# Key and query convolutions read straight from PSUM for all sequences, in a fused long-convolution and routed-FFN layer on one core

## The chip, the cores and the metric

One core of a Trainium2 chip. The metric is the device time of one execution in microseconds (us), lower is better. The core has five engines with queues of their own: TensorE (PE, matmuls and transposes, weight loads as PEld), VectorE (DVE), ScalarE (ACT), GpSimd (POOL) and SyncE (SP, which issues the DMAs). They meet only at semaphores: an instruction waits until a counter has reached a number, and the instruction behind it on the same engine waits with it.

## What is computed

Eight sequences of 256 positions and 256 channels go through a layer of two halves, all in fp32. The reference, cut to what matters here:

```python
q, k, v = (einsum('blh,eh->ble', u, W) + b for W, b in ((Wq, bq), (Wk, bk), (Wv, bv)))   # then channels first
q = dwconv(q, convq_w) + convq_b     # causal, 3 taps per channel, zeros ahead of position 0
k = dwconv(k, convk_w) + convk_b
kv = k * v
y = irfft(rfft(kv, 2 * L) * rfft(ssm_kernel, 2 * L))[..., :L]      # long causal convolution
y = (y + kv * D_skip) * q
x1 = layernorm(u + y @ Wo.T + bo)
# feed-forward half: the upper half of the rows by router score is weighted by sigmoid(score)
x  = layernorm(x1 + routed(gelu(x1 @ w1 + b1) @ w2 + b2))
```

The part that the change touches is the depthwise convolution of q and k: `y[l] = w2 x[l] + w1 x[l-1] + w0 x[l-2]`, per channel, where x is the projection with its bias and is zero ahead of position 0. So a bias that is added to the whole row must not count at the two positions that lie ahead of the row.

## The kernel before

Channels lie on the 128 partitions, in two tiles (`e` = 0, 1), positions along the free dimension. Fp32 products run as three fp32r matmuls (hi x hi, hi x lo, lo x hi); ACT rounds an operand to its hi part and DVE or POOL subtracts to get the lo part (h_lo, u_lo, z_lo, y_lo, kvT_lo, x1T_lo).

The work is software-pipelined by hand. Each engine has a list of its own, `body(i)`, called pass i below (i = 0 to 7): in pass i the kernel does the projections, convolutions, kv and forward transform of sequence i+2, the inverse transform, gate (y2) and output projection of sequence i+1, and the feed-forward half of sequence i. Passes 0 to 5 have all three parts (`front`), passes 6 and 7 are the drain. Sequences 0 and 1 (`FILL` = 2) get their projections and convolutions ahead of the loop. The order within a pass is the order of the calls in `body` of each engine.

PSUM is eight banks of 128 x 512 fp32: `KPS` (bank 5), `VPS` (4) and `QPS` (6) take the projections, `HID` is four banks for the four pairs of hidden tiles of the feed-forward half (hidden groups 0 to 3), `FFN` two banks for its output, `X`, `Y`, `YT` the transforms. `HID` borrows banks of others, here banks 5 and 6 for groups 0 and 3, so a hidden group waits until the bank's former reader is done (`hidden_bank`, L461 to L468).

The convolutions come in two forms:

- For sequences 0 and 1 ACT makes the first tap straight from PSUM (`first_tap`, L609), with a bias that holds the sum over all three taps; DVE adds the other two taps by `shifted` (L789), `acc += w * bank` with the bank's columns shifted; and `mend_edge` (L802), a 128x4 subtraction on DVE, takes the bias back at the two positions where a tap reached ahead of the row. `make_kv` and `gate_y` wait for `edged` there.
- For sequences 2 to 7 ACT copies K (and later in the pass Q) with its bias to `pad`, a tile in SBUF with two zero columns ahead (`evacuate`, L588), then makes the last tap from `pad` (`last_tap`, L597); DVE adds the other two taps from `pad` (`conv`, L776). No edge fix is needed.

On DVE a pass runs: x1T_lo, z (two), z_lo (two), `moments2` of the sequence before, K taps (four), kv (two), `route` (two score products that write `junk`), `gate_y` (y2), y_lo, kvT_lo, Q taps (four), residual1 with its moments, six filter products, gate, residual2 (two, r2). On ACT: evacuate K, x1T_hi, last tap K, z_hi (two), evacuate Q, gelu of groups 0 to 3 with the copy of y in the middle, y_hi, kvT_hi, u_hi, last tap Q, then the normalizations. On POOL: rstd and shift of the second norm, the four h_lo, u_lo, rstd and shift of the first norm, two adds of filter products, and `x_f` + bo. On PE: project K, transpose x1, project V and Q, hidden groups 0 and 1, inverse transform, hidden groups 2 and 3, transposes of y and kv, down product, attention out, forward transform, down product. The semaphore `evacuated` counts ACT's copies to `pad`, `conv_step` DVE's taps, `r2_ready` the tiles of residual2, `gelu_done` the hidden groups through gelu.

Of the kernel before, what the change touches and what calls it, by code (L numbers as in the profile page):

```python
# [40 lines left out]
def program(nc, uT, u, wqkvT, woT, w1, w2, ssmT, drow, bo_in, b2, cols_in, rw_in, tables_in, out):  # L41
# [4 lines left out]
    with ctx:  # L46
# [47 lines left out]
        pad = sb("pad", [P, 2, KD, PAD + L])  # L94
# [42 lines left out]
        HID = [bank[5], bank[0], bank[1], bank[6]]  # L137
# [27 lines left out]
        evacuated, tapped = sem("evacuated"), sem("tapped")  # L165
# [25 lines left out]
        started = [(u_hi_done, FILL), (u_lo_done, FILL), (evacuated, 4 * FILL), (kvT_lo_done, FILL),  # L191
# [100 lines left out]
        def _(pe):  # L292
# [41 lines left out]
            def project(s, which=range(3)):  # L334

                for m in which:
# [4 lines left out]
                    if m == 1:  # L341
                        pe.wait_ge(kvT_hi_done, s)
                        pe.wait_ge(kvT_lo_done, s)
                    elif s == FILL:
                        pe.wait_ge(conv_step[m // 2], 4 * s)
                    else:
                        pe.wait_ge(evacuated, 4 * (s - 1) + 2 + m)
# [113 lines left out]
            def hidden_bank(s, g, mid, front):  # L461
# [3 lines left out]
                if g in (0, 3) and front:  # L465
                    pe.wait_ge(evacuated, 4 * (s + 2) + (2 if g == 0 else 4))
                elif g in (1, 2) and mid:
                    pe.wait_ge(mul_done, 2 * (s + 1) + 2)  # L468
# [112 lines left out]
        def _(act):  # L581
# [6 lines left out]
            def evacuate(s, m):  # L588

                act.wait_ge(qkv_ready, 3 * s + 2 * m + 1)  # L590
                after(act, conv_step[m], 4 * s)
                for e in range(KD):
                    bcol = (C_BK, C_BQ)[m] + e
                    act.activation(pad[:, m, e, PAD:], (KPS, QPS)[m][:, e, :], ACT.Identity,
                                   bias=cols[:, bcol:bcol + 1]).then_inc(evacuated, 1)

            def last_tap(s, m):  # L597

                if m == 0:
                    after(act, kv_ready, 2 * s)  # L600
                else:
                    after(act, y2_ready, s)
                for e in range(KD):
                    act.wait_ge(evacuated, 4 * s + 2 * m + e + 1)
                    wcol, bcol = (C_KW, C_QW)[m] + 2 * KD + e, (C_CKB, C_CQB)[m] + e
                    act.activation(acc[:, m, e, :], pad[:, m, e, PAD:], ACT.Identity, bias=cols[:, bcol:bcol + 1],
                                   scale=cols[:, wcol:wcol + 1]).then_inc(tapped, 1)

# [93 lines left out]
            def body(i, mid=True, front=True, load=True, first=False):  # L702
                if front:
                    evacuate(i + 2, 0)
                split_x1T(i)
                if front:
                    last_tap(i + 2, 0)
# [3 lines left out]
                if front:  # L711
                    evacuate(i + 2, 1)
# [16 lines left out]
                if front:  # L729
                    last_tap(i + 2, 1)  # L730
# [7 lines left out]
            act.wait_ge(zeroed, 4)  # L738
# [36 lines left out]
        def _(dve):  # L775
            def conv(s, m, taps=(1, 0), tiles=range(KD)):  # L776

                for tap in taps:
                    for e in tiles:
                        if tap == 1:  # L780
                            dve.wait_ge(tapped, 4 * s + 2 * m + e + 1)
                        else:
                            dve.wait_ge(conv_step[m], 4 * s + e + 1)
                        wcol = (C_KW, C_QW)[m] + tap * KD + e
                        a = acc[:, m, e, :]
                        dve.scalar_tensor_tensor(out=a, in0=pad[:, m, e, tap:tap + L], scalar=cols[:, wcol:wcol + 1],  # L786
                                                 in1=a, op0=ALU.mult, op1=ALU.add).then_inc(conv_step[m], 1)

# [36 lines left out]
            def make_kv(s):  # L825

                if s >= FILL:
                    dve.wait_ge(qkv_ready, 3 * s + 2)
                after(dve, kvT_ready, s)
                for e in range(KD):  # L830
                    if s < FILL:
# [380 lines left out]
```

## Time and profile before

| | |
|---|---|
| median of 3 runs | 205.93 us (205.34 to 209.98) |
| the profiled execution, its own time | 206.16 us |
| its span, first to last instruction | 204.10 us |
| busy in the span: PE, DVE, ACT, POOL | 188.4, 173.9, 124.9, 117.2 us |
| granted TensorE clock | 1.00 throughout |

The profile is of one execution. A busy time is the sum of an engine's instruction times; instructions of one engine can overlap by their pipelines, so four taps of 0.47 us each can take less than four times 0.47 from start to end. In a timeline consecutive instructions of a line are merged into one row (x4), with the start of the first and the time from there to the end of the last; in square brackets stands how long the engine was idle before it and whose event ended that.

### The profile page before, as it was taken

The numbers are of one execution on the slowest core, as the hardware profiler recorded it, in microseconds if no ns is written. First come the engines' busy times: TensorE is split into PE (matmuls) and PEld (weight loads), VectorE is DVE, ScalarE is ACT, GpSimd is POOL, SyncE is SP. The second block draws the span as 40 slices with busy tenths as digits, with TensorE's granted clock in tenths as the row PEclk, the third lists the DMA queues.
The fourth block names the chain that finished last, engine by engine and source line by source line (L and its number), as shares of the span: only waits on it lengthen the run. The fifth ranks groups of instructions, "written<-read, shape, count | busy, mean of one in ns | idle before, by whom it ended". The sixth has DMA issues, their size and how long they took to land.

```text
span 204.1 us, 4229 instructions
## 1 busy us (share of the span) xinstructions
PE 188.4 (92%) x1444; PEld 180.1 (88%) x1444; DVE 173.9 (85%) x377; ACT 124.9 (61%) x285; POOL 117.2 (57%) x120
## 2 busy tenths in 40 slices
PE   5999888977899999999999999999999999999990
PEld 5778667977899999998999999999999989898990
DVE  0369989998999989998999899998999899747853
ACT  2347477575447982699269945797279923961700
POOL 1176947999563883559272947296446635571211
PEclk9999999999999999999999999999999999999999
DMA  3994003000030004000220004000300030010101
GB/s 125 294 422 153 0 3 104 2 3 0 0 103 3 0 5 148 8 3 2 63 94 0 0 5 154 0 3 0 103 5 2 0 106 0 0 50 5 50 1 53
DMA packets 7131, 10.56 MB, mean 52 GB/s; under 512 B 708, under 2 KB 5063, under 8 KB 6855
## 3 DMA queue, kind: packets, MB, share of 16 engines
q1 hardware_dynamic: 7110, 10.31, 14.8%
q8 instruction: 11, 0.18, 0.4%
q14 instruction: 10, 0.07, 0.1%
HBM read 8.21 MB, written 2.10 MB: 51 GB/s over the span
## 4 chain that ended last, share of the span: by engine, by line
DVE 51%; issue 18%; PE 15%; DMA 6%; ACT 6%; POOL 1%; SPq 1%; DVEq 1%; POOLq 0%; ACTq 0%
DVE acc L786 10%; DMA out<-r 4%; DVE z_lo L871 4%; DVE z L865 4%; PE bank L327 4%; DVE MG L851 3%; DVE r L908 2%; DVE MA L854 2%; DVE junk L923 2%; DVE MB L853 2%; DVE gate L930 2%; DVE MB L854 2%; DVE stats L894 2%; DVE kvT_lo L844 2%; ACT y_hi L649 2%
## 5 line engine op out<-in xcount | busy, mean ns | idle before, releaser
L1097 POOL TENSOR_TENSOR rstd<-var_eps,mhalf 128x2 f32<-128x2 f32 x15 | 11.8, 789 | 56.7 <-DVE var_eps L902 56.7
L1090 POOL TENSOR_TENSOR h_lo<-h_f,h_hi 128x512 fp32r<-128x512 f32 x28 | 39.3, 1433 | 0.0
L674 ACT ACTIVATE h_f<-bank,cols 128x256 f32<-128x256 f32 x64 | 31.4, 498 | 3.5 <-PE bank L458 3.4
L454 PE MATMUL bank<-x1T_hi,w_hi 128*128 128x256 f32 x128 | 32.9, 282 | 0.5 <-ACT x1T_hi L664 0.5
L455 PE MATMUL bank<-x1T_hi,w_lo 128*128 128x256 f32 x128 | 32.7, 280 | 0.0
L501 PE MATMUL bank<-w_hi,h_hi 128*128 128x256 f32 x128 | 32.2, 286 | 0.4 <-ACT h_hi L676 0.4
L502 PE MATMUL bank<-w_lo,h_hi 128*128 128x256 f32 x128 | 31.5, 283 | 0.0
L676 ACT ACTIVATE h_hi<-bank,cols 128x256 fp32r<-128x256 f32 x56 | 28.5, 509 | 0.0
L786 DVE SCALAR_TENSOR_TENSOR acc<-pad,cols,acc 128x256 f32<-128x256 f32 x48 | 25.2, 584 | 0.0
L454 PEld LDWEIGHTS bank<-x1T_hi,w_hi 128*128 128x128 f32 x128 | 24.1, 188 | 0.9 <-ACT x1T_hi L664 0.9
L501 PEld LDWEIGHTS bank<-w_hi,h_hi 128*128 128x128 f32 x128 | 24.1, 189 | 0.8 <-ACT h_hi L676 0.6
L652 ACT ACTIVATE x<-r,shift,rstd 128x256 f32<-128x256 f32 x14 | 7.7, 594 | 27.8 <-POOL shift L1099 27.8
L458 PE MATMUL bank<-x1T_lo,w_hi 128*128 128x256 f32 x128 | 24.2, 280 | 0.0
L455 PEld LDWEIGHTS bank<-x1T_hi,w_lo 128*128 128x128 f32 x128 | 24.1, 188 | 0.0
L502 PEld LDWEIGHTS bank<-w_lo,h_hi 128*128 128x128 f32 x128 | 24.1, 188 | 0.0
L510 PE MATMUL bank<-w_hi,h_lo 128*128 128x256 f32 x128 | 19.8, 287 | 1.3 <-POOL h_lo L1090 1.2
L301 PE MATMUL bank<-u_hi,wqkv_hi 128*128 128x256 f32 x72 | 19.4, 292 | 0.0
L510 PEld LDWEIGHTS bank<-w_hi,h_lo 128*128 128x128 f32 x128 | 16.9, 188 | 2.8 <-POOL h_lo L1090 2.8
L458 PEld LDWEIGHTS bank<-x1T_lo,w_hi 128*128 128x128 f32 x128 | 19.0, 188 | 0.0
L301 PE MATMUL bank<-u_hi,wqkv_lo 128*128 128x256 f32 x72 | 18.7, 282 | 0.0
L639 ACT ACTIVATE z_hi<-z 128x512 fp32r<-128x512 f32 x14 | 8.7, 634 | 12.2 <-DVE z L865 12.2
L888 DVE TENSOR_TENSOR y_lo<-y,y_hi 128x512 fp32r<-128x512 f32 x7 | 10.6, 1509 | 4.9 <-ACT y_hi L649 4.9
(129 smaller groups left out, 531.8 us busy)
## 6 DMA issues: line engine op xcount, KB each, us to landing
x_f<-u_in SPq DMA_DIRECT2D x8, 256.0 KB, 3.0
w_f<-w_in SPq DMA_DIRECT2D x2, 1024.0 KB, 8.3
u_f<-uT_in SPq DMA_DIRECT2D x7, 256.0 KB, 3.6
out<-r SPq DMA_DIRECT2D x7, 256.0 KB, 3.1
wqkv_f<-wqkvT_in SPq DMA_DIRECT2D x3, 256.0 KB, 3.6
tables<-tables_in SPq DMA_DIRECT2D x1, 320.0 KB, 3.9
ssm<-ssmT_in SPq DMA_DIRECT2D x1, 256.0 KB
h_f<-uT_in SPq DMA_DIRECT2D x1, 256.0 KB, 5.6
```

The lines of the kernel that those rows point to most:

```text
L301: pe.matmul(out_ap, a, b, start=n == 0, stop=False)
L454: pe.matmul(HID[g][:, j, :], w1_hi[:, fs[k]], x1T_hi[:, k, :], start=k == 0, stop=False)
L455: pe.matmul(HID[g][:, j, :], w1_lo[:, fs[k]], x1T_hi[:, k, :], start=False, stop=False)
L458: last = pe.matmul(HID[g][:, j, :], w1_hi[:, fs[k]], x1T_lo[:, k, :], start=False, stop=k == KD - 1)
L501: pe.matmul(FFN[t][:, 0, :], h_hi[:, f, ts], w2_hi[:, fs], start=f == 0, stop=False)
L502: pe.matmul(FFN[t][:, 0, :], h_hi[:, f, ts], w2_lo[:, fs], start=False, stop=False)
L510: pe.matmul(FFN[t][:, 0, :], h_lo[:, f, ts], w2_hi[:, f * D:(f + 1) * D], start=False, stop=False)
L674: last = act.activation(h_f[:, g, j, :], HID[g][:, j, :], ACT.Gelu_apprx_tanh, bias=bias)
L676: last = act.activation(h_hi[:, f, :], HID[g][:, j, :], ACT.Gelu_apprx_tanh, bias=bias)
L786: dve.scalar_tensor_tensor(out=a, in0=pad[:, m, e, tap:tap + L], scalar=cols[:, wcol:wcol + 1], in1=a, op0=ALU.mult, op1=ALU.add).then_inc ...
L1090: pool.tensor_tensor(h_lo[:, 2 * g:2 * g + 2, :], h_f[:, g, :, :], h_hi[:, 2 * g:2 * g + 2, :], ALU.subtract).then_inc(h_lo_done, 1)
L1097: pool.tensor_tensor(rstd[n][:, :], var_eps[n][:, :], mhalf[:, :], ALU.pow).then_inc(rstd_done[n], 1)
```

## The change

`pad`, `evacuate`, `last_tap` and `conv` go. Sequences 2 to 7 are handled as 0 and 1 were: `first_tap` on ACT and `shifted` on DVE read the projection in PSUM, and `mend_edge` follows each. K and Q therefore stay in their banks until DVE's last tap, and the banks change hands: hidden group 0 moves from bank 5 to bank 7 (which the first down product also uses), group 3 from bank 6 to bank 5, and bank 6 holds Q alone.

```diff
-        HID = [bank[5], bank[0], bank[1], bank[6]]
+        HID = [bank[7], bank[0], bank[1], bank[5]]
         FFN = [bank[7], bank[2]]
...
# PE, project(s)
-                    elif s == FILL:
+                    else:
                         pe.wait_ge(conv_step[m // 2], 4 * s)
-                    else:
-                        pe.wait_ge(evacuated, 4 * (s - 1) + 2 + m)
+                        if m == 0 and s > FILL:
+                            pe.wait_ge(gelu_done, NG * (s - FILL))
...
# PE, hidden_bank(s, g)
-                if g in (0, 3) and front:
-                    pe.wait_ge(evacuated, 4 * (s + 2) + (2 if g == 0 else 4))
+                if g == 0:
+                    pe.wait_ge(r2_ready, 2 * s + 1)
+                elif g == 3 and front:
+                    pe.wait_ge(conv_step[0], 4 * (s + 2) + 4)
                 elif g in (1, 2) and mid:
                     pe.wait_ge(mul_done, 2 * (s + 1) + 2)
...
# ACT, body(i)
                 if front:
-                    evacuate(i + 2, 0)
+                    first_tap(i + 2, 0)
                 split_x1T(i)
-                if front:
-                    last_tap(i + 2, 0)
                 if mid:
                     split_z(i + 1, 0)
                     split_z(i + 1, 1)
-                if front:
-                    evacuate(i + 2, 1)
...
                 if front:
-                    last_tap(i + 2, 1)
+                    first_tap(i + 2, 1)
...
# DVE, make_kv(s) and gate_y(s): the wait for edged holds for every s
-                if s < FILL:
-                    dve.wait_ge(edged[1], s + 1)
+                dve.wait_ge(edged[1], s + 1)
...
# DVE, body(i)
-                    conv(i + 2, 0)
+                    shifted(i + 2, 0)
+                    mend_edge(i + 2, 0)
                     make_kv(i + 2)
...
                     split_kvT(i + 2)
-                    conv(i + 2, 1)
+                    shifted(i + 2, 1)
+                    mend_edge(i + 2, 1)
...
# POOL, start
-            pool.memset(pad[:, :, :, 0:PAD], 0.0).then_inc(zeroed, 1)
```

How the instructions move is shown at three places. First DVE, in a pass, from the variance of the second norm to the score products. Before, the taps read `pad`:

```order
L902 TENSOR_SCALAR var_eps<-mean_var 128x2
L786 SCALAR_TENSOR_TENSOR acc<-pad,cols,acc 128x256 [waits tapped] x2
L786 SCALAR_TENSOR_TENSOR acc<-pad,cols,acc 128x256 [waits conv_step_k] x2
L838 SCALAR_TENSOR_TENSOR kv<-bank,cols,acc 128x256 [waits conv_step_k,kvT_ready,qkv_ready]
L838 SCALAR_TENSOR_TENSOR kv<-bank,cols,acc 128x256 [waits conv_step_k]
L923 SCALAR_TENSOR_TENSOR junk,score<-x_1,rw 128x256 [waits x1_ready,score_ready,tanh_done,ld_rw]
```

The same place of DVE now (line numbers of the changed file):

```order
L861 TENSOR_SCALAR var_eps<-mean_var 128x2
L762 SCALAR_TENSOR_TENSOR acc<-bank,cols,acc 128x255 [waits tapped] x2
L762 SCALAR_TENSOR_TENSOR acc<-bank,cols,acc 128x254 [waits conv_step_k] x2
L769 TENSOR_TENSOR acc<-acc,edge 128x2x2 [waits conv_step_k]
L798 SCALAR_TENSOR_TENSOR kv<-bank,cols,acc 128x256 [waits edged_k,conv_step_k,qkv_ready,kvT_ready]
L882 SCALAR_TENSOR_TENSOR junk,score<-x_1,rw 128x256 [waits x1_ready,score_ready,tanh_done,ld_rw]
```

The taps read the bank, the edge fix stands between them and kv, and kv waits for it (`edged_k`); the Q taps get a fix behind them in the same way. Second ACT, at the end of the gelus of a pass, from the last gelu to the gate's tanh. Before:

```order
L676 ACTIVATE h_hi<-bank,cols 128x256
L649 ACTIVATE y_hi<-y 128x512 [waits att_ready,y2_ready]
L634 ACTIVATE kvT_hi<-bank 128x512 [waits X_ready,kvT_ready]
L586 ACTIVATE u_hi<-u_f 128x512 [waits qkv_ready,ld_u]
L606 ACTIVATE acc<-pad,cols 128x256 [waits evacuated,y2_ready]
L682 ACTIVATE gate_t<-score,half_rb 128x2 [waits gate_ready,score_ready]
```

Now, at the same place of ACT:

```order
L656 ACTIVATE h_hi<-bank,cols 128x256
L629 ACTIVATE y_hi<-y 128x512 [waits att_ready,y2_ready]
L614 ACTIVATE kvT_hi<-bank 128x512 [waits X_ready,kvT_ready]
L587 ACTIVATE u_hi<-u_f 128x512 [waits qkv_ready,ld_u]
L603 ACTIVATE acc<-bank,tap_bias,cols 128x256 [waits qkv_ready,y2_ready]
L662 ACTIVATE gate_t<-score,half_rb 128x2 [waits gate_ready,score_ready]
```

The Q tap keeps its place; it reads the bank and not `pad`. Third PE, in pass 6, from the transposes of x1 (the first row) to hidden groups 0 and 1. Before:

```order
L446 MATMUL bank<-tables,x_0 128x128 [waits x1_ready]
L311 MATMUL bank<-sel_f 128x128 x2
L454 MATMUL bank<-x1T_hi,w_hi 128x256 [waits x1T_hi_done]
L455 MATMUL bank<-x1T_hi,w_lo 128x256
L454 MATMUL bank<-x1T_hi,w_hi 128x256 [waits mul_done]
```

Now, at the same place of PE:

```order
L445 MATMUL bank<-tables,x_0 128x128 [waits x1_ready]
L310 MATMUL bank<-sel_f 128x128 x2
L453 MATMUL bank<-x1T_hi,w_hi 128x256 [waits r2_ready,x1T_hi_done]
L454 MATMUL bank<-x1T_hi,w_lo 128x256
L453 MATMUL bank<-x1T_hi,w_hi 128x256 [waits mul_done]
```

No matmul moves; group 0 has got a wait for residual2 of the sequence before. In passes 0 to 5 that wait stands in the place of one for ACT's evacuation.

## Rows read from the trace of the kernel before

**Rows 1.** Stretch of pass 3: start:end, length, busy PE, PEld, DVE, ACT, POOL
```profile
104.67:126.50 21.83, 21.80 (x185) 21.59 (x184) 20.67 (x46) 15.49 (x38) 13.26 (x14) 1.00 0.11 38
```

**Rows 2.** Waits of DVE and PEld, 105 to 127 us: total, times, longest
```profile
DVE y_lo L888 <- ACT y_hi L649: 0.7, 1, 0.7
...
PEld bank L510 <- POOL h_lo L1090: 0.2, 1, 0.2
```

**Rows 3.** Timeline of DVE in pass 3: start, length, engine, line, instruction
```profile
110.82 1.67 DVE L786 SCALAR_TENSOR_TENSOR acc<-pad,cols,acc 128x256 f32<-128x256 f32 x4
112.40 0.87 DVE L838 SCALAR_TENSOR_TENSOR kv<-bank,cols,acc 128x256 f32<-128x256 f32 x2
...
116.66 1.65 DVE L888 TENSOR_TENSOR y_lo<-y,y_hi 128x512 fp32r<-128x512 f32 x1 [0.70 <-ACT y_hi L649]
...
118.83 2.10 DVE L786 SCALAR_TENSOR_TENSOR acc<-pad,cols,acc 128x256 f32<-128x256 f32 x4
120.85 0.68 DVE L908 TENSOR_TENSOR r<-bank,x_f 128x512 f32<-128x512 f32 x1
```

**Rows 4.** Timeline of POOL in pass 3
```profile
110.99 0.87 POOL L1097 TENSOR_TENSOR rstd<-var_eps,mhalf 128x2 f32<-128x2 f32 x1 [4.15 <-DVE var_eps L902]
...
112.10 5.65 POOL L1090 TENSOR_TENSOR h_lo<-h_f,h_hi 128x512 fp32r<-128x512 f32 x4
117.72 1.74 POOL L1071 TENSOR_TENSOR u_lo<-u_f,u_hi 128x512 fp32r<-128x512 f32 x1
```

**Rows 5.** Timeline of DVE, then of POOL, ahead of the loop (sequence 1)
```profile
23.05 1.64 DVE L799 SCALAR_TENSOR_TENSOR acc<-bank,cols,acc 128x255 f32<-128x255 f32 x4
24.61 0.97 DVE L806 TENSOR_TENSOR acc<-acc,edge 128x4 f32<-128x4 f32 x1
...
28.95 0.15 DVE L806 TENSOR_TENSOR acc<-acc,edge 128x4 f32<-128x4 f32 x1
...
23.07 2.50 POOL L1103 TENSOR_TENSOR w_lo<-w_f,w_hi 128x512 fp32r<-128x512 f32 x2
```

**Rows 6.** Timeline of ACT: a pair of first taps, then pass 3
```profile
26.33 1.02 ACT L623 ACTIVATE acc<-bank,tap_bias,cols 128x256 f32<-128x256 f32 x2
...
115.99 0.63 ACT L649 ACTIVATE y_hi<-y 128x512 fp32r<-128x512 f32 x1
...
117.53 1.08 ACT L606 ACTIVATE acc<-pad,cols 128x256 f32<-128x256 f32 x2
```

**Rows 7.** Timelines of pass 0: DVE, POOL, PE
```profile
42.13 4.69 DVE L786 SCALAR_TENSOR_TENSOR acc<-pad,cols,acc 128x256 f32<-128x256 f32 x4
...
55.14 0.68 DVE L908 TENSOR_TENSOR r<-bank,x_f 128x512 f32<-128x512 f32 x1
...
46.50 5.55 POOL L1090 TENSOR_TENSOR h_lo<-h_f,h_hi 128x512 fp32r<-128x512 f32 x4
...
52.10 0.50 PE L510 MATMUL bank<-w_hi,h_lo 128*128 128x256 f32 x2 [0.73 <-POOL h_lo L1090]
...
53.76 0.40 PE L305 MATMUL bank<-wo_hi,y_lo 128*128 128x256 f32 x2
```

**Rows 8.** Timelines of pass 3 (DVE, PE) and pass 6 (PE, DVE, ACT)
```profile
105.51 0.88 DVE L937 SCALAR_TENSOR_TENSOR r<-bank,gate,x 128x256 f32<-128x256 f32 x2
...
107.01 0.28 PE L454 MATMUL bank<-x1T_hi,w_hi 128*128 128x256 f32 x1
...
112.68 0.28 PE L454 MATMUL bank<-x1T_hi,w_hi 128*128 128x256 f32 x1
...
169.66 0.39 PE L454 MATMUL bank<-x1T_hi,w_hi 128*128 128x256 f32 x1 [0.24 <-ACT x1T_hi L664]
...
176.62 0.38 PE L501 MATMUL bank<-w_hi,h_hi 128*128 128x256 f32 x1 [0.43 <-ACT h_hi L676]
...
170.51 0.88 DVE L937 SCALAR_TENSOR_TENSOR r<-bank,gate,x 128x256 f32<-128x256 f32 x2
...
176.41 0.64 ACT L644 ACTIVATE y<-bank 128x512 f32<-128x512 f32 x1
```

More of the change, by code:

```diff
@@ L93, in program @@
         x_f = sb("x_f", [P, NT, D])
-        pad = sb("pad", [P, 2, KD, PAD + L])
         acc = sb("acc", [P, 2, KD, L])
@@ L164, in program @@
         qkv_ready = sem("qkv_ready")
-        evacuated, tapped = sem("evacuated"), sem("tapped")
+        tapped = sem("tapped")
         conv_step = [sem("conv_step_k"), sem("conv_step_q")]
@@ L188, in program @@
         shift_done = [sem("shift1_done"), sem("shift2_done")]
-        started = [(u_hi_done, FILL), (u_lo_done, FILL), (evacuated, 4 * FILL), (kvT_lo_done, FILL),
+        started = [(u_hi_done, FILL), (u_lo_done, FILL), (kvT_lo_done, FILL),
                    (z_hi_done, 2), (z_lo_done, 2), (y2_hi_done, 1), (y2_lo_done, 1), (r2_ready, 2), (score_ready, 2), (h_lo_done, NG), (ffn_ready, 2), (gate_ready, 1), (tanh_done, 1),
@@ L586, in split_u @@
                 act.activation(u_hi[:, :, :], u_f[:, :, :], ACT.Copy).then_inc(u_hi_done, 1)
[L588 to L607, printed above, removed]
             def first_tap(s, m):
@@ L735, in body @@
                     norm1(i + 1)
-            act.wait_ge(zeroed, 4)
+            act.wait_ge(zeroed, 3)
             act.activation(gate_t[:, :], mhalf[:, :], ACT.Gelu_apprx_tanh)
@@ L775, in _ @@
         def _(dve):
[L776 to L787, printed above, removed]
             def shifted(s, m, taps=(1, 0)):
@@ L825, in make_kv @@
             def make_kv(s):
-                if s >= FILL:
-                    dve.wait_ge(qkv_ready, 3 * s + 2)
                 after(dve, kvT_ready, s)
                 for e in range(KD):
-                    if s < FILL:
-                        if s == e == 0:
-                            dve.wait_ge(half_ready, 2)
-                        else:
-                            dve.wait_ge(qkv_ready, 3 * s + 2)
-                        dve.wait_ge(edged[0], s + 1)
+                    if s == e == 0:
+                        dve.wait_ge(half_ready, 2)
+                    else:
+                        dve.wait_ge(qkv_ready, 3 * s + 2)
+                    dve.wait_ge(edged[0], s + 1)
                     dve.wait_ge(conv_step[0], 4 * s + 3 + e)
@@ L876, in gate_y @@
                 dve.wait_ge(conv_step[1], 4 * s + 4)
-                if s < FILL:
-                    dve.wait_ge(edged[1], s + 1)
+                dve.wait_ge(edged[1], s + 1)
                 if s == 1:
```

## The prediction

> **What bounds the kernel now.** I read the busy times per stretch first, then the waits, then the timelines of VectorE (DVE), GpSimd (POOL) and ScalarE (ACT) over one pass, and TensorE (PE) last. A pass is one turn of the loop `body(i)`; pass 3 stands for passes 1 to 5, which repeat every 21.8 us. In it PE is busy 21.80 of 21.83 us and DVE 20.67, ACT only 15.49 [rows 1]. So PE and DVE are both nearly full, and the question is which leads. In the waits of that stretch DVE waits for no matmul: what it waits for is its own round trip through ACT (it makes y2, ACT rounds it to y_hi, 0.7 us) [rows 2]. PE's weight loads on the other hand wait 0.2 us for h_lo of POOL, and POOL's work starts when DVE's variance arrives, after 4.15 us of idling [rows 2, 4]. DVE drives POOL, and POOL holds PE by a little: DVE is the loop, with PE some 0.3 us behind it. What lengthens DVE's pass counts almost whole; what shortens it gives at most those 0.3 us per pass.
>
> The second thing to see is when a DVE instruction is slow. The four K taps that read `pad` take 1.67 us beside a mostly idle POOL [rows 3, 4]; the four Q taps take 2.10, and the first of them lies beside u_lo of POOL, which runs to 119.46 [rows 3, 4]. y_lo takes 1.65 us and ends at 118.31, just after the four h_lo of POOL end at 117.75 [rows 3, 4]. The taps of sequence 1, which read PSUM already, took 1.64 for four although POOL was subtracting weights all along (23.07 to 25.57); the edge fix behind them, 128x4 elements, then took 0.97 and ended at 25.58, as POOL's instructions ended; with POOL idle the same fix took 0.15 [rows 5]. So a DVE instruction with both tensor inputs in SBUF stands until POOL's running instruction ends, and one with an input in PSUM doesn't.
>
> **The change, part by part.** The sum is made against the profiled execution, 206.16 us (a span of 204.10 and 2.06 around it); the median of the runs, 205.93, lies 0.23 lower.
>
> *ACT.* Per pass eight activations become four. I cost that at nothing: ACT is idle for 6.3 us of a pass [rows 1], and y_hi can't start before DVE has made y2. But the two Q taps that stay are the last link in a row: y_hi, kvT_hi, u_hi, taps.
>
> *DVE, the taps.* Eight per pass before and after. Four from PSUM cost 1.64, four from SBUF 1.67 [rows 3, 5], so reading PSUM is free here. Bounds: the K side gains 0.03, the Q side up to 2.10 - 1.64 = 0.46. A rule speaks against this part: the Trainium skill, VectorE: DVE Perf Modes, section "Rules for kernel authors", advises to copy PSUM to SBUF first "if you'll do many ops", and its section on the TRN2 errata gives a fixed term of 120 cycles for a PSUM source against 58 for SBUF. By that, as an estimate from the page, eight taps a pass would cost 8 x 62 cycles, 0.5 us, and six passes 3.1 us more. The two rows of four taps show no such difference, so it gets no chance of its own.
>
> *DVE, the edge fix and the phase against POOL.* One fix is added behind the K taps and one behind the Q taps; kv waits for the first. Counted from the first K tap, C = 110.82, in pass 3 before: kv at +1.58, y_lo at +5.84, the Q taps at +8.01, residual1 at +10.03 [rows 3]. Now afterwards. POOL's rstd starts at +0.17 and takes 0.87 beside the K taps [rows 4]; without them some 0.7, so h_lo starts at about +1.1 instead of 112.10, which is +1.28, and isn't blocked by the taps. Two weight subtractions of that size took 2.50 [rows 5], 1.25 each, so the first h_lo runs to +2.35. The fix is issued at +1.56 (four taps at 0.39) and stands until +2.35; kv starts at +2.5, the first score product (`junk`) would at +3.3 and stands until the second h_lo ends at +3.65; 0.39 of work (256 columns, as a tap), the third h_lo to +5.25, the second score product to +5.6. y2 is done at +6.3; before, ACT took it at 115.99 = +5.17 [rows 6]. y_lo is better off: POOL's fourth h_lo ends at +6.85, before y_hi is ready at +7.0, so y_lo takes 0.6 instead of 1.65 and kvT_lo ends at +8.25. Now ACT binds: y_hi starts at +6.35, the Q taps start 1.54 later as they do before (115.99 to 117.53) and take 1.02, as the pair that reads PSUM did [rows 6]: +8.95. The four taps of DVE run from there to +10.5, the fix finds POOL idle (0.07), and residual1 starts at +10.58. Against +10.03 that is 0.55 us per pass later. Bounds for this item: -0.46 (the fix free, the Q side's gain kept) and +1.1 (the fix held 0.8 and nothing given back by y_lo). I take +0.55, as the row of the blocked fix is the nearest. Passes 1 to 5: 5 x 0.55 = +2.75.
>
> *Pass 0.* Here the K taps take 4.69 us, one POOL instruction between each [rows 7]. From PSUM they take 1.6 and end at 43.70; the fix then stands for what is left of a POOL instruction, at most 1.25 [rows 5], I take 0.9, so kv starts near 44.7 and no longer near 46.8. But PE doesn't get it: POOL's h_lo started at 46.50 behind other work, and that gains some 0.5 where the taps no longer come between; with two score products (0.39 each) and y_lo (0.6) now ahead of or between the four (1.25 each at most), the last ends by 46.0 + 0.8 + 0.6 + 5.0 = 52.4 at the latest, I take 52.1, as before (46.50 + 5.55); PE waited for it to 52.10 [rows 7] and does so still. Attention out therefore ends at 54.16 as before (53.76 + 0.40), and residual1, ready on DVE's side, starts at 54.2 instead of 55.14 [rows 7]: -0.94. Bounds 0 and -2.1.
>
> *Waits of PE.* Hidden group 3 now waits for the last K tap of DVE instead of ACT's evacuation of Q. In pass 3 it starts at 112.68 [rows 8] and the last tap ends at about 112.5: 0.2 us of room, and the taps don't move. If PE runs up to it, it waits there and no longer at h_lo; queued behind it on PE are the transposes and the down products, and ACT's last gelu waits for it, with 0.8 us of room before POOL's fourth h_lo at +5.6. Cost 0; without that cover it is the second rival. Hidden group 0 now waits for residual2 of the sequence before: free in passes 1 to 5, where residual2 of the first tile ended at about 106.0 and group 0 started at 107.01 [rows 8]. In pass 6 nothing projects ahead of it: PE starts group 0 at 169.66, and residual2 ends at 170.99 (170.51 + 0.48) [rows 8]: 1.35 late. Queued behind are all hidden groups and the inverse transform. Of the 1.35, PE has 0.43 in its wait for h_hi at 176.62 and ACT some more: the inverse would end at 177.05 - 0.27 = 176.8 where it was 175.5, so y is copied at 177.05 instead of 176.41 [rows 8]; the transposes behind start 0.56 later, and through y2 and attention out that reaches the end: +0.56 (bounds 0 and 1.35).
>
> *Rest.* One memset less on POOL at the start lies beside the first loads; the new waits of the K and Q projections (the last gelu, the last Q tap of the pass before) are satisfied about ten matmul groups earlier. Cost 0.
>
> Sum: -0.94 + 2.75 + 0.56 = +2.37; 206.16 + 2.37 = 208.5, and against the median 208.3. I take 208.4, 1.1% slower.
>
> **The rivals.**
> *Not slower.* Place: the edge fix and POOL's phase. If POOL's instructions fall so that the fix and the score products stand no longer than before, the 0.55 is gone and pass 0's gain stays: 206.16 - 0.94 + 0.56 = 205.8. For it: the score products stood before too, and y_lo is certain to gain. Against it: the first h_lo is in flight 0.45 us before the fix in every pass, since both hang on the same variance.
> *Much slower.* Place: the last K tap that hidden group 3 waits for. If PE comes late enough that the last gelu ends after +5.6, POOL's fourth h_lo moves behind y_hi, y_lo stands for it as it does now (1.65), and the second fix stands for u_lo: +1.1 per pass, 206.16 - 0.94 + 5.5 + 0.56 = 211.3. It decides from 0.8 us of lateness on; before, PE is about 0.1 from its bound.
> *Faster.* DVE keeps the Q side's 0.46, its fixes cost nothing, and PE's 0.3 per pass and 1.6 of pass 0 come through: 206.16 - 1.6 - 5 x 0.28 + 0.56 = 203.7. Against it: PE's own stream fills 21.80 of 21.83 us.
>
> **How the numbers follow.** Forecast 0.52, not slower 0.28, much slower 0.14, faster 0.06. About 2% (4.1 us) is what a measurement of this kernel tells from no change. Much slower lies beyond it with most of its weight, the forecast with a little where the bound of +1.1 is neared: slower 0.13; faster 0.03 (the last rival's tail); within 2% 0.84. The range leaves out the faster rival and the far end of the slow one: 204.8 to 211.0.
>
> **What would show it.** The profile afterwards should show the edge fix at some 0.8 us in the K place and 0.1 in the Q place, eight taps at about 0.47 each with no slow ones in pass 0, y_lo at 0.7, Q taps of DVE waiting for ACT, a pass of about 22.4 us, PE waiting for a K tap or h_lo in each pass and for residual2 by over 1 us in pass 6. If the pass stays at 21.8 or below, the phase argument is wrong; if PE's waits for residual2 show up in passes 1 to 5, or its wait for the K taps exceeds 0.8, the slow rival is right.

## The result, and the profile after

The changed kernel is a little faster, not slower: over the undisturbed runs of the first comparison its time is 0.9885 of that before (95% interval 0.9845 to 0.9925), and in a second comparison with many more runs of before 0.9931 (0.9886 to 0.9977). The profiled execution took 203.87 us, with a span of 201.4 against 204.1. I had predicted 208.4.

Of the 2.7 us between the two spans half is not the change's. The four K taps of pass 0 began at 42.13 before [rows 7] and at 40.77 after, and ahead of the loop the code is the same but for one memset. A second trace of each kernel (the first experiments below) put them at 42.22 and 42.06; what sets this start is read in the last section. Those two traces are compared here; each stretch is read from the starts of VectorE's (DVE's) instructions in the timeline.

| stretch of the span (us) | before, again | after, again | difference | predicted |
|---|---|---|---|---|
| start to first K tap of pass 0 | 42.22 | 42.06 | -0.16 | 0 |
| first K tap to residual1 of pass 0 | 13.03 | 11.82 | -1.21 | -0.94 |
| residual1 of pass 0 to that of pass 5 | 108.93 | 108.12 | -0.81 | +2.75 |
| residual1 of pass 5 to the end | 40.02 | 40.70 | +0.68 | +0.56 |
| span | 204.2 | 202.7 | -1.5 | +2.4 |

Two steps hold and the third has the wrong sign. Where passes 1 to 5 should have grown, they shrank as a whole: from one residual1 to the next they differ by +0.13, -0.51, -0.26, -0.25 and +0.08 us. All of it lies in one part of a pass. From residual1 of pass 3 to the first K tap of pass 4 every trace of this case has 11.78 to 11.81 us, so what a steady pass gains or loses lies between its first K tap and its residual1. The stretch of pass 3 after, to be held against [rows 1] (start:end, length, busy PE, PEld, DVE, ACT, POOL):

```profile
101.67:123.22 21.55, 21.55 (x186) 21.55 (x183) 19.75 (x47) 13.98 (x33) 12.30 (x14) 1.00 0.14 39
```

A pass is 21.55 us where it was 21.83. The waits of the kernel after, 102 to 123 us, beside [rows 2]:

```profile
ACT z_hi L619 <- DVE z L825: 1.6, 1, 1.6
ACT acc L603 <- PE bank L304: 1.2, 1, 1.2
ACT h_f L654 <- PE bank L457: 1.1, 2, 0.8
DVE y_lo L847 <- ACT y_hi L629: 1.0, 1, 1.0
...
POOL h_lo L1051 <- ACT h_hi L656: 0.8, 2, 0.6
```

The direction has turned. Before, TensorE's (PE's) weight loads waited for h_lo of GpSimd (POOL). Now no row has PE waiting: ScalarE's (ACT's) gelu waits for PE's hidden group, POOL waits for that gelu, and DVE for ACT. PE leads. The timeline of DVE in pass 3 after, beside [rows 3]:

```profile
107.88 1.65 DVE L762 SCALAR_TENSOR_TENSOR acc<-bank,cols,acc 128x255 f32<-128x255 f32 x4
109.44 0.84 DVE L769 TENSOR_TENSOR acc<-acc,edge 128x4 f32<-128x4 f32 x1
110.49 0.88 DVE L798 SCALAR_TENSOR_TENSOR kv<-bank,cols,acc 128x256 f32<-128x256 f32 x2 [0.21 <-DVE acc L769]
111.28 0.52 DVE L882 SCALAR_TENSOR_TENSOR junk<-x,rw 128x256 f32<-128x256 f32 x1
...
111.84 0.42 DVE L882 SCALAR_TENSOR_TENSOR junk<-x,rw 128x256 f32<-128x256 f32 x1
...
112.36 0.69 DVE L842 TENSOR_TENSOR y<-bank,acc 128x512 f32<-128x512 f32 x1
114.09 1.36 DVE L847 TENSOR_TENSOR y_lo<-y,y_hi 128x512 fp32r<-128x512 f32 x1 [1.03 <-ACT y_hi L629]
...
116.01 1.65 DVE L762 SCALAR_TENSOR_TENSOR acc<-bank,cols,acc 128x255 f32<-128x255 f32 x4
117.58 0.16 DVE L769 TENSOR_TENSOR acc<-acc,edge 128x4 f32<-128x4 f32 x1
117.65 0.68 DVE L867 TENSOR_TENSOR r<-bank,x_f 128x512 f32<-128x512 f32 x1
```

And POOL in the same pass, beside [rows 4]:

```profile
108.97 2.55 POOL L1051 TENSOR_TENSOR h_lo<-h_f,h_hi 128x512 fp32r<-128x512 f32 x2
112.16 1.28 POOL L1051 TENSOR_TENSOR h_lo<-h_f,h_hi 128x512 fp32r<-128x512 f32 x1 [0.64 <-ACT h_hi L656]
113.61 1.29 POOL L1051 TENSOR_TENSOR h_lo<-h_f,h_hi 128x512 fp32r<-128x512 f32 x1 [0.17 <-ACT h_hi L656]
```

The edge fix behind the K taps stands 0.84 us, and kv starts 2.61 after the first tap: as predicted. Then the two part. The four h_lo were to follow back to back, as before; instead POOL idles 0.64 us after the second, because ACT's third gelu isn't there yet, and the score products (`junk`) fall about that gap: 0.52 and 0.42 us, where the second took 1.38 before (113.96 in that trace). K taps to residual1 is 9.77 us: 10.03 before, 10.58 forecast.

In pass 0 the K taps take 1.64 us and residual1 comes 11.82 after their start, against 13.01 [rows 7] (DVE after):

```profile
40.77 1.64 DVE L762 SCALAR_TENSOR_TENSOR acc<-bank,cols,acc 128x255 f32<-128x255 f32 x4
42.33 0.93 DVE L769 TENSOR_TENSOR acc<-acc,edge 128x4 f32<-128x4 f32 x1
...
52.59 0.69 DVE L867 TENSOR_TENSOR r<-bank,x_f 128x512 f32<-128x512 f32 x1 [0.93 <-issue]
```

In pass 6 hidden group 0 waits for residual2, as predicted, beside [rows 8] (PE, then DVE, after):

```profile
167.78 0.36 PE L453 MATMUL bank<-x1T_hi,w_hi 128*128 128x256 f32 x1 [1.68 <-DVE r L896]
...
167.15 0.88 DVE L896 SCALAR_TENSOR_TENSOR r<-bank,gate,x 128x256 f32<-128x256 f32 x2
```

### The profile page after: what moved, and what is told of

Same layout as the page of the kernel before. It is cut to its first block, busy times and chain, and to the rows that moved or that the text cites. A ratio compares the mean times of both kernels' runs of the same rounds, so it can differ in the third digit from the quotient of the medians.

```text
span 201.4 us, 4217 instructions
## 1 busy us (share of the span) xinstructions
PE 184.9 (92%) x1444; PEld 178.3 (89%) x1444; DVE 167.5 (83%) x389; ACT 115.7 (57%) x261; POOL 111.4 (55%) x119
## 4 chain that ended last, share of the span: by engine, by line
PE 66%; DVE 12%; POOL 8%; issue 6%; DMA 2%; ACT 2%; SPq 1%; POOLq 0%; DVEq 0%; ACTq 0%
PE bank L300 15%; PE bank L304 8%; PE bank L453 7%; PE bank L454 6%; PE bank L457 6%; PE bank L502 5%; PE bank L503 5%; PE bank L511 5%; POOL w_lo L1064 3%; POOL h_lo L1051 2%; DMA ssm<-ssmT_in 2%; DVE acc L762 2%; PE bank L445 1%; PE bank L425 1%; DVE MG L811 1%
## 5 line engine op out<-in xcount | busy, mean ns | idle before, releaser
L1058 POOL TENSOR_TENSOR rstd<-var_eps,mhalf 128x2 f32<-128x2 f32 x15 | 11.0, 735 | 54.9 <-DVE var_eps L861 54.9
L1051 POOL TENSOR_TENSOR h_lo<-h_f,h_hi 128x512 fp32r<-128x512 f32 x28 | 36.5, 1317 | 5.3 <-ACT h_hi L656 5.3
L654 ACT ACTIVATE h_f<-bank,cols 128x256 f32<-128x256 f32 x64 | 30.6, 485 | 9.2 <-PE bank L457 9.0
L762 DVE SCALAR_TENSOR_TENSOR acc<-bank,cols,acc 128x255 f32<-128x255 f32 (+1 forms) x64 | 26.5, 472 | 1.6 <-ACT acc L603 1.6
L656 ACT ACTIVATE h_hi<-bank,cols 128x256 fp32r<-128x256 f32 x56 | 27.6, 493 | 0.0
L603 ACT ACTIVATE acc<-bank,tap_bias,cols 128x256 f32<-128x256 f32 x32 | 16.7, 582 | 12.3 <-PE bank L304 6.4
L511 PE MATMUL bank<-w_hi,h_lo 128*128 128x256 f32 x128 | 18.4, 284 | 1.7 <-POOL h_lo L1051 1.7
```

The lines of the kernel that those rows point to most:

```text
L511: pe.matmul(FFN[t][:, 0, :], h_lo[:, f, ts], w2_hi[:, f * D:(f + 1) * D], start=False, stop=False)
L603: act.activation(acc[:, m, e, :], projected(s, 2 * m, e), ACT.Identity, bias=tap_bias[:, 1 - m, e, 2:3], scale=cols[:, wcol:wcol + 1]).the ...
L654: last = act.activation(h_f[:, g, j, :], HID[g][:, j, :], ACT.Gelu_apprx_tanh, bias=bias)
L656: last = act.activation(h_hi[:, f, :], HID[g][:, j, :], ACT.Gelu_apprx_tanh, bias=bias)
L762: dve.scalar_tensor_tensor(out=a, in0=projected(s, 2 * m, e)[:, 0:L - PAD + tap], scalar=cols[:, wcol:wcol + 1], in1=a, op0=ALU.mult, op1= ...
L1051: pool.tensor_tensor(h_lo[:, 2 * g:2 * g + 2, :], h_f[:, g, :, :], h_hi[:, 2 * g:2 * g + 2, :], ALU.subtract).then_inc(h_lo_done, 1)
```

## The experiments

All are variants of the changed kernel or of the kernel before; "long" and "short" are used of a pass from the fifth experiment on. "Pass" is the distance of one gate of DVE to the next, in passes 2 to 4; residual1 is its start in the span. Where a side goes through `pad`, it has `evacuate`, `last_tap` and `conv` of the kernel before on ACT and DVE, and the diffs show only the calls that change.

| kernel | K taps of pass 0 | residual1, pass 0 | residual1, pass 5 | pass |
|---|---|---|---|---|
| before, again | 42.22 | 55.25 | 164.18 | 21.81 |
| after, again | 42.06 | 53.88 | 162.00 | 21.55 |
| K of pass 0 alone | 42.12 | 54.18 | 163.05 | 21.82 |
| K of all alone | 42.10 | 54.18 | 164.31 | 22.17 to 22.25 |
| Q of all alone | 42.08 | 54.70 | 162.11 | 21.46 to 21.52 |
| all but K of pass 0 | 42.09 | 54.72 | 162.13 | 21.52 |
| after, six products late | 42.15 | 53.98 | 165.57 | 22.01 |

**1. The kernel before, again.** No edit.

> The kernel before, unchanged, for a second trace. Theory 'start is chance': the 1.36 us by which the changed kernel was ahead when its first K taps of the loop began (40.77 against 42.13) don't belong to the change; then this trace has those taps anywhere from 40.5 to 42.2. Theory 'start belongs to the change' (one memset and one semaphore count less ahead of ScalarE's first instructions): the taps begin at 42.0 to 42.3 again. Both: the gate of a pass comes every 21.8 us, TensorE waits for h_lo by 0.2 to 0.3 in a pass.

Taps at 42.22, a pass of 21.81 us, all as in the first trace. Alone it doesn't decide about the start.

**2. The changed kernel, again.** No edit.

> The changed kernel, unchanged. Ratio to before 0.985 to 0.993. 'Start is chance': the first K taps of the loop begin anywhere from 40.5 to 42.2 here too, and the part of the gain that stays whatever the start is some 1.3 us (0.994). 'Start belongs to the change': they begin at 40.6 to 41.0 again and the ratio is 0.988. Both: a pass of 21.55 us with TensorE busy all through.

Taps at 42.06: the early start of the first trace doesn't belong to the change. The pass is 21.55 again. POOL in pass 1, for the experiments on delay below:

```profile
66.91 2.53 POOL L1051 TENSOR_TENSOR h_lo<-h_f,h_hi 128x512 fp32r<-128x512 f32 x2
70.34 1.28 POOL L1051 TENSOR_TENSOR h_lo<-h_f,h_hi 128x512 fp32r<-128x512 f32 x1 [0.90 <-ACT h_hi L656]
```

The gap ahead of the third h_lo is 0.90 us there.

**3. Hidden group 0 in a free bank in passes 6 and 7.** Bank 6 holds Q alone and is done with after pass 5.

```diff
+        def hid(s, g):
+            return bank[6] if g == 0 and s >= 6 else HID[g]
...
-                if g == 0:
+                if g == 0 and front:
                     pe.wait_ge(r2_ready, 2 * s + 1)
+                elif g == 0 and mid:
+                    pe.wait_ge(conv_step[1], 4 * (s + 2))
+                elif g == 0:
+                    pe.wait_ge(gelu_done, NG * (s - 1) + 1)
```

> The changed kernel with hidden group 0 in the free bank of Q in passes 6 and 7, so that it doesn't wait for residual2. If that wait costs what I read from the trace, TensorE's 1.68 us of waiting in pass 6 are gone and the end comes 0.5 to 0.7 us earlier than in the changed kernel (ratio to before some 0.003 lower). If pass 6 is held by ScalarE's gelus or by VectorE in any case, nothing changes (within 0.2 us).

Gate of pass 5 to gate of pass 6 is 13.90 us (172.03 to 185.93), against 14.55 in the changed kernel (168.22 to 182.77) and 13.93 before (170.40 to 184.33): 0.65 back, the whole of it. The granted clock is 0.98 over this trace as a whole, but 1.00 from 168 to 186 us, as in the other two; and experiment 12, with the same bank, has 13.92. PE's waits from 170 to 188 us of this kernel are four, none of them for residual2:

```profile
PE bank L510 <- ACT h_hi L664: 0.4, 1, 0.4
PE bank L449 <- ACT x L640: 0.3, 1, 0.3
PE bank L457 <- ACT x1T_hi L652: 0.2, 1, 0.2
...
```

Its time is 0.988 (0.9826 to 0.9934) of that before, beside 0.9931 of the changed kernel against the same runs. It beats the kernel before, and by this stretch of the trace the changed kernel too; the times alone, with intervals that overlap, don't show the latter.

**4. K of sequence 2 alone from PSUM.** All later K and Q go through `pad` again; the banks stay as in the changed kernel.

```diff
                 if front:
-                    first_tap(i + 2, 0)
+                    if i == 0: first_tap(i + 2, 0)
+                    else: evacuate(i + 2, 0)
...
-                    first_tap(i + 2, 1)
+                    last_tap(i + 2, 1)
```

> Only K of sequence 2 (pass 0) is read from PSUM, all later K and Q go through the padded tile; banks as in the changed kernel. Theory 'lead' (what decides is that VectorE is ahead of TensorE after pass 0, so that the gelus of groups 2 and 3 leave gaps on GpSimd): passes 1 to 5 come every 21.55 us here too, 206.2 - 1.0 - 1.3 + 0.6 = 204.5. Theory 'taps' (in each pass the taps from PSUM are themselves cheaper): passes at 21.8 us, only pass 0 gains: 206.2 - 1.0 + 0.6 = 205.8. The start may move either by 1.4.

K taps to residual1 in pass 0 is 12.06 us, 0.97 less than before: the forecast's -0.94, measured alone. And the pass stays at 21.82. 'Taps' holds, 'lead' falls: the head start of pass 0 doesn't make later passes shorter. The banks have changed hands here as in the changed kernel, so that part of the change does nothing to a steady pass. (The ratio, 1.007 with 1.0029 to 1.0111, holds the wait of pass 6 as well, and in the profiled execution a granted clock of 0.91 from 160 to 180 us.)

**5. DVE late once.** Six products in pass 1, 2.35 us.

```diff
+                if i == 1:
+                    for n in range(6):
+                        dve.scalar_tensor_tensor(out=idle[:, n, :], in0=rw[:, :], scalar=1.0, in1=rw[:, :], op0=ALU.mult, op1=ALU.mult)
                 if not first:
                     moments2(i - 1)
```

> The changed kernel with six extra products of 256 columns on VectorE, once, in pass 1 ahead of the moments (6 x 0.39 = 2.35 us; their result goes nowhere). Theory 'lock' (the state of my prediction exists: once VectorE is late, GpSimd's four h_lo follow back to back, the edge fix and both score products stand, and the pass stays long): K taps to residual1 10.4 to 10.6 us and a pass of 22.0 to 22.2 us in passes 2 to 5, 3.5 to 4.5 us more than the changed kernel at the end. Theory 'rates' (VectorE's own loop is shorter than TensorE's 21.55 us, so it gets ahead again by itself): 9.8 us and 21.55 us again by pass 3 at the latest, 1.5 to 2.4 us more at the end.

'Lock': the pass is 22.01 us in each of passes 2 to 4 after the one delay, and doesn't recover in them; the span is 3.6 us longer than in experiment 2 (206.3 to 202.7; ratio to before 1.0076, 1.0012 to 1.0141). This is the long pass, DVE first, then POOL:

```profile
111.88 1.65 DVE L763 SCALAR_TENSOR_TENSOR acc<-bank,cols,acc 128x255 f32<-128x255 f32 x4
113.45 0.84 DVE L770 TENSOR_TENSOR acc<-acc,edge 128x4 f32<-128x4 f32 x1
114.50 0.88 DVE L799 SCALAR_TENSOR_TENSOR kv<-bank,cols,acc 128x256 f32<-128x256 f32 x2 [0.21 <-DVE acc L770]
115.29 0.51 DVE L883 SCALAR_TENSOR_TENSOR junk<-x,rw 128x256 f32<-128x256 f32 x1
...
115.84 1.39 DVE L883 SCALAR_TENSOR_TENSOR junk<-x,rw 128x256 f32<-128x256 f32 x1
...
117.16 0.68 DVE L843 TENSOR_TENSOR y<-bank,acc 128x512 f32<-128x512 f32 x1
118.54 0.69 DVE L848 TENSOR_TENSOR y_lo<-y,y_hi 128x512 fp32r<-128x512 f32 x1 [0.70 <-ACT y_hi L630]
...
120.45 1.65 DVE L763 SCALAR_TENSOR_TENSOR acc<-bank,cols,acc 128x255 f32<-128x255 f32 x4 [0.62 <-ACT acc L604]
122.02 0.15 DVE L770 TENSOR_TENSOR acc<-acc,edge 128x4 f32<-128x4 f32 x1
122.09 0.69 DVE L868 TENSOR_TENSOR r<-bank,x_f 128x512 f32<-128x512 f32 x1
...
112.98 5.40 POOL L1056 TENSOR_TENSOR h_lo<-h_f,h_hi 128x512 fp32r<-128x512 f32 x4
```

It is the pass of the prediction, item by item: four h_lo without a gap (5.40), a second score product that stands (1.39), y_lo short (0.69), the Q taps waiting 0.62 for ACT. K taps to residual1 is 10.21, where 10.58 was forecast. PE is held again: from 60 to 150 us its weight loads wait for DVE's K tap (hidden group 3) three times, 1.5 us together with 1.1 in the pass of the delay, and for ACT's x ahead of the transposes of x1 by 0.2 in each pass. In experiment 2 the same stretch has no wait of theirs.

**6. K side alone** (Q of sequences 2 to 7 through `pad`).

```diff
-                    first_tap(i + 2, 1)
+                    last_tap(i + 2, 1)
...
-                    shifted(i + 2, 1)
-                    mend_edge(i + 2, 1)
+                    conv(i + 2, 1)
```

> K of all sequences from PSUM with its edge fix, Q of sequences 2 to 7 through the padded tile. Theory 'Q taps' (the gain per pass is the slow pair of Q taps, 2.10 us to 1.65, that stood for u_lo): Q taps at 2.10 again, a pass of 21.8 to 22.0 us. Theory 'K taps' (h_lo no longer interleaved with them): a pass of 21.55 to 21.6 us. Pass 0 gains 0.9 to 1.2 us from K taps to residual1 in both.

The pass is 22.2 us, longer than before, though pass 0 gains 0.95; residual1 of pass 5 comes at 164.31, no earlier than before (ratio 1.0028, 0.9986 to 1.0069). POOL's gap ahead of the third h_lo is 0.73 us in pass 1, 0.21 in pass 2 and gone in pass 3: the head start is used up. Pass 3 (DVE, then POOL) shows the h_lo back to back and Q taps that stand for u_lo:

```profile
118.40 2.32 DVE L809 SCALAR_TENSOR_TENSOR acc<-pad,cols,acc 128x256 f32<-128x256 f32 x4 [0.20 <-ACT acc L619]
...
111.34 5.41 POOL L1111 TENSOR_TENSOR h_lo<-h_f,h_hi 128x512 fp32r<-128x512 f32 x4
...
117.95 1.29 POOL L1092 TENSOR_TENSOR u_lo<-u_f,u_hi 128x512 fp32r<-128x512 f32 x1 [1.21 <-ACT u_hi L599]
```

**7. Q side alone** (K of sequences 2 to 7 through `pad`).

```diff
-                    first_tap(i + 2, 0)
+                    evacuate(i + 2, 0)
...
-                    shifted(i + 2, 0)
-                    mend_edge(i + 2, 0)
+                    conv(i + 2, 0)
```

> Q of all sequences from PSUM with its edge fix, K of sequences 2 to 7 through the padded tile. Theory 'Q taps': a pass of 21.55 us with TensorE full, Q taps 1.65 us, no gain in pass 0. Theory 'K taps': a pass of 21.8 us.

The pass is 21.52 us in pass 3, PE full, and residual1 of pass 5 at 162.11: the gain of the whole change in passes 1 to 5, from the Q side alone. The K taps of pass 0 take 4.70 again. The Q taps after u_lo (DVE, then POOL):

```profile
117.47 1.66 DVE L822 SCALAR_TENSOR_TENSOR acc<-bank,cols,acc 128x255 f32<-128x255 f32 x4
...
116.60 1.49 POOL L1092 TENSOR_TENSOR u_lo<-u_f,u_hi 128x512 fp32r<-128x512 f32 x1 [0.23 <-ACT u_hi L599]
```

The taps run through u_lo without a stall. Counted from the first K tap of pass 3 they start at +8.08, as before (+8.01 [rows 3]), and residual1 at +9.72 and not +10.03: the gain lies in the taps. ACT has lost its evacuation of Q too, some 0.8 us ahead of the gelus, but its first gelu now waits 0.76 us for PE; no run separates the two. (Ratio 0.9962, 0.9909 to 1.0014.)

**8. Without the edge fixes of sequences 2 to 7.**

```diff
-                    mend_edge(i + 2, 0)
...
-                    mend_edge(i + 2, 1)
```

> The changed kernel without the edge fixes of sequences 2 to 7: the bias that reaches ahead of the row isn't taken back at two positions. If TensorE's stream is the bound of passes 1 to 5 and the fix lies beside VectorE's wait for y_hi, a pass is 21.55 us as before and the wait for y_hi grows by 0.5 to 1.1 us; the end within 0.4 us of the changed kernel. If the fix costs on the path, a pass gets shorter than 21.5 us, and the end comes over 1 us earlier.

The pass is 21.53 us, so the two fixes cost 0.02 us, and PE's own stream is the bound. But the wait for y_hi stays at 1.0, which I had not expected: without the fix it is the second score product that stands, and y waits for PE (DVE in pass 3):

```profile
113.52 0.42 DVE L884 SCALAR_TENSOR_TENSOR junk<-x,rw 128x256 f32<-128x256 f32 x1
...
113.98 1.39 DVE L884 SCALAR_TENSOR_TENSOR junk<-x,rw 128x256 f32<-128x256 f32 x1
...
115.72 0.69 DVE L844 TENSOR_TENSOR y<-bank,acc 128x512 f32<-128x512 f32 x1 [0.34 <-PE bank L425]
```

The end says nothing here: granted clocks of 0.987 to 0.997 hide a difference of that size (ratio 0.9976, 0.9932 to 1.0021).

**9 and 10. DVE late by one product, and by three.** As experiment 5, with another count.

```diff
-                    for n in range(6):
+                    for n in range(1):      # 9;  range(3): 10
```

> As the run with six extra products, with one: VectorE is 0.39 us late once, in pass 1. Theory 'gap' (GpSimd's wait for h_hi ahead of its third h_lo, 0.90 us in pass 1 of the changed kernel, is what VectorE may lose before the long state takes over): 0.39 is less, so the pass stays at 21.55 us, K taps to residual1 9.8, the end within 0.4 us of the changed kernel. Rival 'any delay': a pass of 22.0 us.

> The same with three products, 1.18 us late once. Theory 'gap': 1.18 is more than 0.90, so passes 2 to 5 take 22.0 us and K taps to residual1 10.2, 2 to 3 us more at the end than the changed kernel. Rival 'rates' in a weaker form (only a delay of over 2 us holds): 21.55 us again from pass 3 on.

POOL in pass 1, of one product late, then of three:

```profile
71.73 2.55 POOL L1056 TENSOR_TENSOR h_lo<-h_f,h_hi 128x512 fp32r<-128x512 f32 x2
74.79 2.75 POOL L1056 TENSOR_TENSOR h_lo<-h_f,h_hi 128x512 fp32r<-128x512 f32 x2 [0.51 <-ACT h_hi L657]
```

```profile
72.37 5.40 POOL L1056 TENSOR_TENSOR h_lo<-h_f,h_hi 128x512 fp32r<-128x512 f32 x4
```

With 0.39 us of delay the gap shrinks from 0.90 to 0.51 and the passes stay at 21.56; with 1.18 the gap is gone and passes 2 and 4 take 22.02 (pass 3 took 23.31: there kv started 0.35 later behind the fix and both score products stood, 1.40 and 1.45; the pass behind it was 22.02 again). The border lies between. The times of these two say less than their passes (three products: ratio 1.0369, 1.031 to 1.0427; one product: 205.92 us at a granted clock of 0.99 and 209.08 at 0.98): both traces reach the K taps of pass 0 at 45.0, some 3 us late, in a part of the program that the edit doesn't touch (see the last section).

**11. All but K of pass 0.** As experiment 7, for sequence 2 alone.

```diff
-                    first_tap(i + 2, 0)
+                    if i == 0: evacuate(i + 2, 0)
+                    else: first_tap(i + 2, 0)
```

> The changed kernel with K of sequence 2 (pass 0) alone through the padded tile: the head start of pass 0 is taken away and all later passes are those of the changed kernel. Without it VectorE should reach the K taps of pass 1 some 0.7 us later (66.5 and not 65.8, as where only Q reads PSUM). Theory 'gap': 0.7 is a little less than 0.90, so it stays at 21.55 us, with GpSimd's wait ahead of the third h_lo some 0.2 us in pass 1. Rival 'the head start decides': 22.0 us in each pass, some 2.5 us more at the end than the changed kernel.

The pass is 21.52 us and the gap of pass 1 is 0.44, not 0.2:

```profile
70.60 2.76 POOL L1111 TENSOR_TENSOR h_lo<-h_f,h_hi 128x512 fp32r<-128x512 f32 x2 [0.44 <-ACT h_hi L689]
```

So the head start of pass 0 isn't what puts the kernel into the short pass. It isn't even worth much: residual1 of pass 0 comes 0.84 later than in the changed kernel (54.72 to 53.88), that of pass 5 only 0.13 (162.13 to 162.00), and the spans are the same, 202.7. (Ratio 0.9992, 0.9947 to 1.0037; the times don't tell it from the changed kernel.)

**12. K of pass 0, Q of all, free bank.** Experiments 3, 4 and 7 together: five edge fixes fewer than in experiment 3.

> K of sequence 2 and Q of all sequences from PSUM, K of sequences 3 to 7 through the padded tile, hidden group 0 in the free bank in passes 6 and 7. Five edge fixes fewer than the changed kernel. If TensorE's stream is the bound of passes 1 to 5 (21.5 us), this is as fast as the changed kernel with the free bank (ratio to before 0.988), and no faster. If VectorE's shorter list counts, passes of 21.4 us and a ratio of 0.984.

A pass of 21.52 us and 0.9909 (0.9878 to 0.994): no faster than experiment 3 (0.988). PE's stream is the bound of the steady passes, and a shorter list on DVE brings nothing there. Pass 5 of this trace is longer, 22.58 us from gate to gate where experiment 3 has 22.14: its K taps, from `pad`, meet POOL's h_lo and take 2.71.

## Why the prediction was wrong

*What bounds the kernel.* Right for before: K of pass 0 alone moves the whole kernel by what DVE gains (experiment 4), and the pass stays at 21.8. I also had what is to be won, PE's 0.3 us per pass: 0.26 was won, 21.81 to 21.55.

*The taps from PSUM.* Right that the four cost the same from either side, 1.65 and 1.67 us. The rule that I had set against them (the Trainium skill, VectorE: DVE Perf Modes, on the TRN2 errata: a larger fixed term for PSUM sources) isn't borne out by this trace. What I gave too little weight is that on the Q side the source changes more than that: from `pad` the taps take 2.10 to 2.32 us beside u_lo ([rows 3], experiment 6), from the bank 1.65. I carried this 0.46 only as an end of the range. The Trainium skill, SBUF — State Buffer, section "Who interferes with whom", has it that a DVE instruction with two SBUF inputs contends with a GpSimd instruction that reads SBUF, and one with at most one SBUF input, outside the 2-port perf modes, doesn't; the trace agrees.

*The edge fix and the phase against POOL: the step that failed.* I forecast +0.55 us per pass, +2.75 in all; measured is -0.81. By the sign that I had named myself, a pass at 21.8 or below, the argument is wrong for the changed kernel. The mechanism is real: a pass in which the fix stands, the h_lo follow back to back and the Q taps wait for ACT exists, repeats itself, and is slower than before (experiment 5: 22.01 against 21.81, so +0.20 and not +0.55). What was wrong is that the changed kernel would be in it. I took the moments at which POOL finds h_hi ready from the trace of before, counted from DVE's first K tap. But those moments hang on PE, and the first K tap on DVE; once the Q taps stop standing for u_lo, DVE comes to that tap earlier relative to PE. The start of hidden group 2 on PE in pass 3 shows it, before, after and in the long pass of experiment 5:

```profile
111.25 0.28 PE L454 MATMUL bank<-x1T_hi,w_hi 128*128 128x256 f32 x1
...
108.88 0.28 PE L453 MATMUL bank<-x1T_hi,w_hi 128*128 128x256 f32 x1
...
112.08 0.28 PE L454 MATMUL bank<-x1T_hi,w_hi 128*128 128x256 f32 x1
```

Against DVE's first K tap (110.82, 107.88, 111.88) that is +0.43, +1.00 and +0.20: DVE is 0.57 earlier after the change, in pass 1 0.81, and later again in the long pass. When it is early, POOL has a gap after the second h_lo, the products run in it, and the fix's 0.84 costs 0.02 (experiment 8). The sum for DVE alone was made with two clocks that the change itself moves against each other. That the Q side does it, and not the head start of pass 0, is shown by experiments 6, 7 and 11; that it is a matter of phase, by 9 and 10: the same instructions, 0.39 us late, stay short, 1.18 us late, stay long.

*Its size in the long pass.* 10.21 and not 10.58: I let the second product do its own 0.39 us after the third h_lo. Counted from the first K tap, y, queued behind it, starts at +5.28 (117.16 - 111.88) where I had +5.6 or later.

*Pass 0.* -0.94 forecast, -0.97 alone (experiment 4) and -1.21 with the Q side. But in the changed kernel, where PE leads, 0.7 of it is lost again by pass 5 (experiment 11): what counted on its own was credited to the end too.

*Pass 6.* +0.56 forecast, 0.65 measured by taking the wait away (experiment 3); PE waits 1.68 there, not 1.35. Right, though the working itself gives 0.64 for the copy of y (177.05 - 176.41) and then takes 0.56, for which no row stands.

*The rivals.* 'Not slower' (205.8) named the place: the score products stand no longer. It left out what PE's stream then lets through; the second trace of the changed kernel took 204.86. 'Faster' named the Q side's 0.46 and PE's 0.28 per pass; I set it aside because PE's stream filled 21.80 of 21.83 us. A modelled busy time can't show that: PE is as full in the long pass (22.00 of 22.00 us, 104 to 126 us of experiment 5) as in the short one. The weight loads tell the two apart: 21.55 of 21.55 us in the short pass, 21.64 of 22.01 in the long one, and 21.59 of 21.83 in [rows 1], where I didn't use it. That the figure of 'faster', 203.7, meets the profiled 203.87 is half chance, 1.36 of it being the early start; without that it would have been 205.2. 'Much slower' hung on PE waiting for a K tap; in passes 1 to 5 of the changed kernel it never did, in the long pass of experiment 5 by 0.2 us.

What stays open is why PE's first projection takes two lengths (last section), and why kv came 0.35 later in the one pass of 23.31 (experiment 10).

## What to carry to other kernels

Where two engines of nearly equal length drive each other, a change can move their phase, and with it which instructions collide: work out the pass from the engine that leads after the change, and don't carry the meeting points of the old trace over. A single delay on one engine (a few idle products, once) shows in one run whether such a kernel has two passes that hold, and how far it is from the border. And look for the half of a change that brings the gain: here the Q side alone gave all of it in the steady passes, the K side alone a loss.

## What the runs showed of the hardware

- The same instructions give two passes that hold, 21.55 and 22.01 us, by nothing but how late DVE is, once: between 0.39 and 1.18 us decide.
- In the long pass a stand wasn't added in full to the instruction's own time. The second product of experiment 5 began at 115.84 and y behind it at 117.16, while the third h_lo ended at about 116.96 (the fourth starts there): 0.2 us after POOL, not 0.39.
- Standing moves along: with the edge fix it is the fix that waits 0.84 us for POOL and the products run free (0.52, 0.42); without it the second product takes 1.39.
- DVE and POOL meet not only at semaphores, and the start of the program hangs on one such meeting: the edge fix of sequence 0 (the changed kernel's first trace, its second, and experiment 10 with POOL):

```profile
9.12 0.15 DVE L769 TENSOR_TENSOR acc<-acc,edge 128x4 f32<-128x4 f32 x1
...
10.76 0.68 DVE L769 TENSOR_TENSOR acc<-acc,edge 128x4 f32<-128x4 f32 x1
...
10.75 3.64 DVE L770 TENSOR_TENSOR acc<-acc,edge 128x4 f32<-128x4 f32 x1
...
10.53 2.48 POOL L1069 TENSOR_TENSOR wqkv_lo<-wqkv_f,wqkv_hi 128x512 fp32r<-128x512 f32 x2
12.97 1.39 POOL L1049 TENSOR_TENSOR x_f<-x_f,bo 128x256 f32<-128x256 f32 x2
```

In the first trace the fix ends before POOL's weight subtractions begin (10.07). In the second it stands for the first of them (10.14, two in 2.50), in experiment 10 until four POOL instructions have ended, at 14.36. The first K tap of pass 0 follows at 40.77, 42.06 and 45.01. The traces of before have 0.69 and 0.68, experiments 3, 8 and 9 have 2.60 to 3.04. Why it stands for one POOL instruction here and for four there, no run shows.

- In the first trace the fix comes early because ACT's first two taps, which wait for two equal pairs of PE's first matmuls, come 0.78 us apart (6.57 and 7.35) and not 1.62 (7.36 and 8.98 in the second). From 5 to 10 us these matmuls take 391 ns in the mean in the first trace and 646 in the second, with a granted clock of 1.00 in both; what makes the difference isn't shown.
- The times of the changed kernel in experiment 2 fall in two groups, 202.7 to 203.0 and 204.5 to 205.1 us, and those of the kernel before beside them too, 204.6 to 205.4 and 205.9 to 206.6. That the start makes these groups is likely by its size, and wasn't tried; group against group the means are 2.1 and 1.5 us lower. A kernel measured by few runs can be off by such a start.
